# Filling products in front of layer 0 taken out, the fourth x turned behind layer 0 of the first batch

### What does this kernel compute?

```
x = x + (einsum('bnh,boh->bno', x, W0[id0]) + b0[id0])                    # layer 0
h = relu(x @ W1[id1] + b1[id1]);  y = x + h @ W2[id1] + b2[id1]           # adapter
x = x + layernorm(y) * gamma[id1] + beta[id1]
x = x + gated_memory(x, Wg, Wn1, Wsoma, Wtemp, Wout, ...)                 # same weights for all batches
x = x + stencil(x, zX, zY, zR)
```

### What was edited?

On TensorE's list alone, `x_turn(3)` moves from the front to behind `spread_ln(2)`, the two calls of `warm_up` with four products each are taken out (two instructions for each product), and `l0(0, 0)` stands in front of `spread_ln(0)`.

```
             x_turn(0)
             x_turn(1)
             x_turn(2)
-            x_turn(3)
-            warm_up(1)
-            warm_up(0)
+            l0(0, 0)
             spread_ln(0)
-            l0(0, 0)
             l0(0, 1)
             spread_ln(1)
             spread_ln(2)
+            x_turn(3)
             blend_rows()
             x1_turn(0)
             l0(1, 0)
```

### What did one profiled run look like?

The page is one execution under the profiler, slowest core; times in us unless marked ns, Lnnn a source line. Parts: engine busy times, 40 slices in busy tenths (PEclk is TensorE's granted clock), DMA queues, the critical chain, the costliest instruction groups (busy, mean ns, idle before and its releaser), DMA issues.

```text
span 162.0 us, 2326 instructions; the slowest of 8 cores (145.4 to 162.0 us)
## 1 busy us (share of the span) xinstructions
PE 150.1 (93%) x800; PEld 120.1 (74%) x800; DVE 108.3 (67%) x230; ACT 69.9 (43%) x148; POOL 70.7 (44%) x96
## 2 busy tenths in 40 slices
PE   3949999999999999995999999999999998999990
PEld 2748555465688999985998969699998574897730
DVE  2088555618797697976557879883456778957781
ACT  4526840345666939227203645441333123356231
POOL 5277781473033103488836300258871951540110
PEclk9986988888888888887688888888888888888887
DMA  6679899999682291000000000000000000002003
GB/s 108 176 244 262 202 294 300 307 280 356 192 159 102 48 282 65 0 0 4 0 0 0 0 4 2 0 0 4 0 0 0 0 4 0 0 0 112 19 0 130
DMA packets 6525, 14.81 MB, mean 91 GB/s; under 512 B 690, under 2 KB 1202, under 8 KB 6514
## 3 DMA queue, kind: packets, MB, share of 16 engines
q1 hardware_dynamic: 4466, 8.13, 17.8%
q0 software_dynamic: 1776, 6.43, 12.7%
q10 hardware_dynamic: 272, 0.11, 0.4%
HBM read 13.62 MB, written 1.05 MB: 91 GB/s over the span
## 4 chain that ended last, share of the span: by engine, by line
PE 88%; DMA 5%; ACT 2%; SPq 1%; DVE 1%; issue 1%
PE bank L1324 35%; PE bank L1355 10%; PE bank L1495 8%; PE bank L1531 8%; DMA work<-in_x 5%; PE bank L1317 5%; PE bank L1509 3%; PE bank L1380 3%; PE bank L1375 3%; PE bank L1468 3%; PE bank L1585 2%; PE bank L1578 1%; PE bank L1540 1%; PE bank L1333 1%; DVE x2h L1004 1%
## 5 line engine op out<-in xcount | busy, mean ns | idle before, releaser
L1324 PE MATMUL bank<-x2h,wg_r 128*128 128x256 f32 x192 | 28.6, 316 | 0.9 <-DVE x2h L1004 0.9
L1324 PEld LDWEIGHTS bank<-x2h,wg_r 128*128 128x128 f32 x192 | 27.6, 228 | 1.3 <-DVE x2h L1004 1.1
L429 POOL TENSOR_TENSOR work<-work 128x448 f32<-128x448 f32 (+6 forms) x28 | 22.0, 786 | 6.9 <-DVE work L1057 4.7
L1057 DVE TENSOR_TENSOR work<-bank,work 128x512 f32<-128x512 f32 (+7 forms) x32 | 13.1, 451 | 11.5 <-PE bank L1468 8.5
L1317 PE MATMUL bank<-ident,work 128*128 128x128 f32 x64 | 11.9, 322 | 4.2 <-DMA work<-in_x 2.3
L1495 PE MATMUL bank<-gh,amath 128*128 128x512 f32 x48 | 15.0, 450 | 0.0
L1317 PEld LDWEIGHTS bank<-ident,work 128*128 128x128 f32 x64 | 8.7, 161 | 7.9 <-DMA work<-in_x 2.9
L1531 PE MATMUL bank<-wout_r,x2h 128*128 128x512 f32 x48 | 13.9, 445 | 0.0
L1324 PEld LDWEIGHTS bank<-th,wtemp_r 128*128 128x128 f32 x96 | 13.1, 218 | 0.6 <-issue 0.6
L1324 PE MATMUL bank<-x2h,wsoma_r 128*128 128x256 f32 x96 | 13.6, 304 | 0.0
L1324 PE MATMUL bank<-th,wtemp_r 128*128 128x256 f32 x96 | 13.6, 305 | 0.0
(11 more groups left out here) (199 smaller groups left out, 291.5 us busy)
## 6 DMA issues: line engine op xcount, KB each, us to landing
work<-in_x SPq DMA_DIRECT2D x4, 256.0 KB, 5.0
work<-in_L_cond_Wg SPq DMA_DIRECT2D x1, 1024.0 KB, 15.5
w_land<-in_L_cond_Wg SPq DMA_DIRECT2D x1, 1024.0 KB, 11.0
work<-in_L_cond_Wsoma SPq DMA_DIRECT2D x1, 1024.0 KB, 11.2
w_land<-in_L_cond_Wtemp SPq DMA_DIRECT2D x1, 1024.0 KB, 7.0
w_land<-in_L_cond_Wout SPq DMA_DIRECT2D x1, 1024.0 KB, 6.6
gamma_beta_t<-in_vec_rows SPq DMA_DIRECT2D x1, 512.0 KB, 7.5
out<-w_land SPq DMA_DIRECT2D x2, 256.0 KB, 2.1
```

Of the source, the lines that this page charges most:

```text
L429: g_.tensor_tensor(dst, dst, src, ALU.add).then_inc(S["acc_ready"], 1)
L1057: ins = v_.tensor_tensor(dst, src, g_q[p][:, 2 * half:2 * half + 2, :, 0:width], ALU.mult)
L1324: ins = mm(dst, weight[:, w_part, first_block + a, o * P:(o + 1) * P], act[:, x_part, a], start=(not onto and a + w_part + x_part == 0), s ...
```

### How long did it take before?

| | before |
|---|---|
| time, median of 3 runs | 163.88 us |
| time of the profiled execution | 163.7 us |
| span of the slowest core (core 0) | 162.0 us |
| spans of cores 1 to 7 | 160.4, 150.3, 147.1, 145.7, 148.9, 145.4, 147.7 us |
| mean granted TensorE clock, cores 0 and 1 | 0.817, 0.834 |
| the same, cores 2 to 7 | 0.976 to 1.000 |
| TensorE busy, core 0 | 150.1 us (93%) |
| VectorE, ScalarE, GpSimd busy, core 0 | 108.3, 69.9, 70.7 us |

### What was expected?

It took TensorE as the bound, busy 150.1 of the slowest core's 162.0 us. Terms -0.2, +0.5 and +0.7 gave about +1.0 us, 164.9 us; predicted 164.8 us, between 163.2 and 166.4, chance of faster 0.14.

### What happened to the run time?

The kernel now needs 7.4% less time.

The kernel takes 151.81 us (median of 6 executions, 149.86 to 163.53) against 163.8 us before (6 executions, 163.01 to 164.22): a ratio of 0.926, 95% interval 0.916 to 0.937. The forecast was 164.8 us, 163.2 to 166.4. One of the six executions after the change had cores 6 and 7 at a clock of 0.834 and 0.809 and took 163.53 us; the ratio leaves it out.

What follows compares the result with a forecast made beforehand.

Steps and rivals of the forecast that it cites:

- The way to the other side: Strongest counter-case: lighter front delays the slowest core's clock drop to 0.81 by about 5 us, 1.0 us, ending at 162.9 us.
- No more than 0.4 us from an earlier second half of layer 0 (-0.2 us): Front: layer 0's second half, waiting for its gather until 16.7 us, starts 0 to 0.4 us sooner; counted as -0.2 us.
- The turn of the fourth x, now behind layer 0, costs 0.5 us: Front: the fourth x's turn now stands behind layer 0's second half, on the chain of waits, for 0.52 us; counted +0.5.
- Layer 0 slow without filling (+0.7 us): Front: TensorE idles before both halves; the second half's 1.72 us of products cost up to 1.7 us more; counted +0.7.
- The sum at the front (+1.0 us): Front: -0.2 for the earlier start, +0.5 for the turn, +0.7 for slow products: about +1.0 us, 164.9 us.

### Why was the prediction wrong?

**The main cause.** The gain of 12 us is TensorE's clock and not the order of its work. Before the change, a pair of cores (0 and 1 in the profile) was granted 0.81, and at times 0.50, from 19.2 us to the end and took 162.0 and 160.4 us, while the other six, with the same program, took 145.4 to 150.3 us. The metric is the slowest core, so it read the lowered pair. After the change no core is lowered in five of six executions, and all end between 144.8 and 150.2 us. The kernel before, in the one execution seen without a lowered pair, took 151.68 us; after, the median is 151.81 us. The change moves how often the clock falls, and at an equal clock next to nothing.

**What bounds the kernel (TensorE).** The prediction took TensorE as the bound, and that is right: it has 88% of the chain of waits of core 0. But the prediction read the 162.0 us as the kernel's own speed. The list of cores, with 0.817 and 0.834 beside 0.976 to 1.000, said that some 12 us of it was clock. The step that failed is this one: the clock of the slowest core was taken as given, the sum had no term for it, and a change of the front got +1.0 us.

**The way to the other side.** The prediction did name the clock: a lighter front would put the drop off by 5 us, worth 1.0 us, 162.9 us in all. The direction was right. The size was not, since the drop is no date that moves: in most executions it does not come at all, and that is worth 12 us. The price was off too. The prediction took a fifth of the time spent at 0.81; measured are some 14 us on 142 us (162.0 and 160.4 us against 147.5 us on average), a tenth. Also, the fall came at 19.2 us and not near 18. At 12 us, even a chance of one in ten would have outweighed the +1.0 us of the sum.

**No more than 0.4 us from an earlier second half of layer 0 (-0.2 us).** Mis-sized, and the wait was the wrong one. The prediction let the second half wait for its gather of weights, landed 7.1 us after its issue, until 16.7 us. On core 4 it started at 15.87 us after the change, on core 2 at 15.92, on cores 0 and 1 at 16.33 and 16.60, and on none of them was TensorE idle ahead of it. On core 7 it started 6.2 us after the gather's issue, so 7.1 us is no fixed price. What held it was the first half at half speed: with the order changed and the filling kept it started at 14.57 us on core 0.

**The turn of the fourth x, now behind layer 0, costs 0.5 us.** Right: 0.44 us on core 4 (18.45 to 18.89 us).

**Layer 0 slow without filling (+0.7 us).** Right in kind. With the filling alone taken out, its eight products took 6.00 us on core 0 instead of 3.60 us. With the whole change it is the first half that is slow, 2.8 us, and that puts off the second (see above); the second half, which the prediction priced, takes 1.3 us on core 4 and 2.2 us on core 0. Nor was there idle time ahead of it, as the prediction had it.

**The sum at the front (+1.0 us).** Wrong in sign. The first adapter product, averaged over the eight cores of each profile, starts at 22.06 us after the change and at 22.93 us before, so 0.9 us sooner (one execution each; the cores spread over 1.5 us and 2.7 us). With the order changed and the filling kept it starts at 21.50 us on average, with the filling out and the old order at 23.65 us. The order wins 1.4 us, the missing filling costs 0.7 us. Little of it is seen in the spans: the mean over the cores is 147.3 us after the change, and 147.5 us over the six that kept their clock before.

**What lowers the clock.** "Lowered" means a mean clock under 0.85; cores fall in pairs (0 and 1, 2 and 3, and so on). The runs show:

- Either half of the change is enough. Filling out, order kept: 152.33 us. Order changed, filling kept: 150.84 us. No lowered pair in 4 executions of each, where the kernel before was lowered in 6 of 7.
- It is not the amount of filling. The same filling moved ahead of the fourth turn took 163.02 us, lowered in 10 of 10 executions; the new order with even more filling took 151.56 us.
- It is not that TensorE runs without a hole. The first of those two had a hole of 3.08 us ahead of layer 0 and lost the clock; the second had none on core 0 and kept it.
- Swapping only the first row product with layer 0's first half took 163.88 us, as before. It nearly halved the share of lowered pairs all the same (10 of 20, against 47 of 52), and so did the filling moved ahead of the fourth turn (20 of 40).
- With layer 0's halves parted by 2 us of narrow products on the identity the kernel took 153.52 us, none lowered in 6 executions; parted by 1.8 us of wide products on real data 164.01 us, a pair lowered in 4 of 6 executions. By pairs that is none of 24 and 4 of 24, against 22 of 24 in the kernel before.

What the kernels that lose the clock early share is layer 0 of the first batch at full speed from 14.3 us on, and on both cores of the pair. In the profiled executions eight pairs were lowered, and in each both cores ran all eight products at full speed. In the old order without narrow products between the halves, thirteen other pairs had a core that was slower (3.71 to 6.31 us instead of 3.60 us where the halves ran together), and none of them was lowered. So taking the filling out most likely works through the slow layer 0. The pair need not run it at the same moment: in the swapped kernel cores 0 and 1 began 1.6 us apart and fell together. Nor is it enough. These are layer 0's products on cores 0, 1, 6 and 7 in the kernel before, alike to 0.2 us; cores 0 and 1 lost the clock, cores 6 and 7 kept it:

```profile
15.25 3.60 PE L1355 MATMUL bank<-w_land,work 128*128 128x512 f32 x8
15.11 3.60 PE L1355 MATMUL bank<-w_land,work 128*128 128x512 f32 x8
15.08 3.59 PE L1355 MATMUL bank<-w_land,work 128*128 128x512 f32 x8
15.13 3.60 PE L1355 MATMUL bank<-w_land,work 128*128 128x512 f32 x8
```

That the full-speed run of wide products brings the fall on is thus well supported, as something that makes it likely and not as something that forces it. How the new order keeps the clock is open. With its filling kept, layer 0 runs at full speed and its halves start 2.0 to 2.4 us apart, hardly more than the 1.95 us of the swapped kernel, which lost the clock; but the first half starts at 12.1 to 13.0 us (with still more filling, at 13.9 us at the latest) instead of the 14.35 to 15.97 us of the swapped kernel's lowered cores, and what follows the second half differs. No run changed one of these alone. Open, too, is whether the width or the data of the products counts.

The Trainium skill, page "TensorE: Matmul & The Clock Gate", Part 1 (The HAM clock gate), describes a peak-current limiter that takes the whole die's clock to 13/16 once three of its cores run dense matmuls, and says that all-zero or all-ones operands do not trip it. 13/16 is 0.8125, and the traces show 0.81; that it is this limiter, no run shows. The narrow products, identity times identity and so mostly zeros, lowered no pair when they parted the halves, which fits, but no run here changed the data alone. On the whole die the traces differ, and they decide: pairs of cores fell, two cores of a die while the other two stayed above 0.97, and with all eight cores at dense work 5 of 6 executions after the change showed no fall at all.

### What carries over to other kernels?

Read the clock of every core before costing anything: where the slowest core is at 0.82 and others are at 1.00 with the same program, the first question is what a change does to that, since 12 us hung on it here and at most 1.4 us on the order itself. The early falls came within a few microseconds of the first dense stretch of wide products at full speed, so changes there need several executions and the clocks of all cores, not one time. Where the slowest core sets the time, count the lowered pairs: a change from 22 of 24 pairs to 4 of 24 left the median where it was. Filling that keeps TensorE fast can cost more than it gives: ahead of layer 0 in the old order it made that layer 2.4 us faster on a core, and with it went the clock. In the new order the same filling did no harm (150.84 us).

### What did the hardware show?

- A third granted clock, 0.81, beside 1.00 and 0.50. It came to both cores of a pair together (19.1 to 19.3 us on cores 0 and 1) and held to the end of the kernel, but for a stretch of 0.50 from 76 to 79 us on core 0. From the fall to the end it cost a tenth of the time, not the fifth that the ratio of clocks suggests.
- It also comes late: in the kernel with wide products between the halves, cores 4 and 5 fell at 21.2 and 21.4 us, and cores 0 and 1 only between 75 and 80 us, with means of 0.904 and 0.893 and spans of 155.8 and 155.7 us. The windows of core 0 (columns: window, its length, busy time of TensorE, its weight loads, VectorE, ScalarE and GpSimd, granted clock, DMA share, GB/s):

```profile
70.00:80.00 10.00, 8.90 (x68) 8.56 (x69) 7.74 (x14) 3.25 (x8) 8.97 (x12) 0.96 0.01 2
80.00:90.00 10.00, 10.00 (x57) 7.86 (x56) 8.00 (x18) 5.73 (x13) 2.88 (x3) 0.81 0.01 2
```

- Chips differ in how readily they do it. The kernel before had 10 of 28 pairs lowered on one chip and 47 of 52 on another, and its time was the same (163.3 and 164.0 us), since one pair is enough.
- A long hole does not always slow what follows. After 3.08 us of idle, with the filling and a turn ahead of it, layer 0 ran in 3.60 us; without filling, after holes of 2.11 and 2.30 us with one turn between, it took 6.00 us.
